# Window attention with an int8-quantized output: VectorE's order in a step, and how often the output's maximum is taken

### What is the reference?

```python
q, k, v = (to_heads(q), to_heads(k), to_heads(v))      # each was fq'd
attn = jnp.einsum('bhmc,bhnc->bhmn', q, k)
attn = fq(attn) + fq(bias, axis=0)[None]
attn = fq(attn)
attn = jax.nn.softmax(attn, axis=3)
out = jnp.einsum('bhmn,bhnc->bhmc', attn, v)
out = quant_linear(out, Wout, bout)                    # fq(out) @ fq(Wout, axis=0).T + bout
```

### What does the change do?

VectorE's order in a step was: logits, reciprocal, maxima, division, and in each fourth step a maximum over the 768 output values of the last four pairs (with a wait for the division just before it). It becomes: logits, reciprocal, the maximum over the 192 output values of the pair divided in the step before, division, maxima. The maximum is taken in every step, of one pair; `o_stat` and `o_run` grow from 4 to 16 columns, and one step is added at the end.

```diff
-LAG_A2, LAG_MX, LAG_L, LAG_E, LAG_PV, LAG_N = 1, 2, 3, 4, 6, 7
+LAG_A2, LAG_MX, LAG_L, LAG_E, LAG_PV, LAG_N, LAG_S = 1, 2, 3, 4, 6, 7, 8
...
-        ost = sb("o_stat", [P, UP // 4], F32)
-        orun = sb("o_run", [P, UP // 4], F32)
+        ost = sb("o_stat", [P, UP], F32)
+        orun = sb("o_run", [P, UP], F32)
...
-            for j in range(LAG_N):
+            for j in range(LAG_S):
                 step(TAIL + j, j, lambda lag: lag > j)
...
                     v.reciprocal(rec[:], po[:, 0:12 * H1].rearrange("p (x c) -> p x c", c=H1)[:, :, HD]).then_inc(recd, 1)
-                if stage(LAG_MX):
-                    m, r = n - LAG_MX, (l - LAG_MX) % 4
-                    dve.wait_ge(td, m + 1)
-                    if stage(LAG_MX + 4):
-                        dve.wait_ge(lgd, m - 3)
-                    v.tensor_reduce(nmx[r][:], pt[:, 0:5].rearrange("p c (w n) -> p c w n", w=2)[:, :, :, 0:N], AX.X, ALU.max,
-                                    negate=True).then_inc(mxd, 1)
+                if stage(LAG_S):
+                    m, lm = n - LAG_S, (l - LAG_S) % (2 * UP)
+                    k, j = lm // UP, lm % UP
+                    dve.wait_ge(nrm, m + 1)
+                    v.tensor_reduce(ost[:, j:j + 1], o[k][:, j], AX.XY, ALU.max, apply_absolute_value=True).then_inc(ch2, 1)
+                    if j == UP - 1:
+                        dve.wait_ge(ch2, (UP + 1) * unit_of(n, l) + UP)
+                        v.tensor_tensor(orun[:], orun[:], ost[:], ALU.max).then_inc(ch2, 1)
+                        dve.wait_ge(ch2, (UP + 1) * unit_of(n, l) + UP + 1)
+                        v.memset(mark[:], 0.0).then_inc(ostd, 1)
                 if stage(LAG_N):
...
                     v.tensor_tensor(dst, src, rr, ALU.mult).then_inc(nrm, 1)
-                if stage(LAG_N):
-                    m, lm = n - LAG_N, (l - LAG_N) % (2 * UP)
-                    k, j = lm // UP, lm % UP
-                    if j % 4 == 3:
-                        dve.wait_ge(nrm, m + 1)
-                        v.tensor_reduce(ost[:, j // 4:j // 4 + 1], o[k][:, j - 3:j + 1], AX.XYZ, ALU.max, apply_absolute_value=True).then_inc(ch2, 1)
-                    if j == UP - 1:
-                        dve.wait_ge(ch2, 5 * unit_of(n, l) + 4)
-                        v.tensor_tensor(orun[:], orun[:], ost[:], ALU.max).then_inc(ch2, 1)
-                        dve.wait_ge(ch2, 5 * unit_of(n, l) + 5)
-                        v.memset(mark[:], 0.0).then_inc(ostd, 1)
+                if stage(LAG_MX):
+                    m, r = n - LAG_MX, (l - LAG_MX) % 4
+                    dve.wait_ge(td, m + 1)
+                    if stage(LAG_MX + 4):
+                        dve.wait_ge(lgd, m - 3)
+                    v.tensor_reduce(nmx[r][:], pt[:, 0:5].rearrange("p c (w n) -> p c w n", w=2)[:, :, :, 0:N], AX.X, ALU.max,
+                                    negate=True).then_inc(mxd, 1)
 
             def unit_of(n, l):
 
-                m, lm = n - LAG_N, (l - LAG_N) % (2 * UP)
+                m, lm = n - LAG_S, (l - LAG_S) % (2 * UP)
                 return (m - lm) // UP + lm // UP
```

### What does the profiler show before the change?

The page is one execution under the profiler, slowest core; times in us unless marked ns, Lnnn a source line. Parts: engine busy times, 40 slices in busy tenths (PEclk is TensorE's granted clock), DMA queues, the critical chain, the costliest instruction groups (busy, mean ns, idle before and its releaser), DMA issues. The chain is left out here.

```text
span 5206.8 us, 116329 instructions
## 1 busy us (share of the span) xinstructions
PE 4047.9 (78%) x40394; PEld 2563.9 (49%) x40394; DVE 3995.9 (77%) x6728; ACT 3275.6 (63%) x5602; POOL 1512.0 (29%) x1844
## 2 busy tenths in 40 slices
PE   1687776775787878787746658998589999999999
PEld 1333544543566666666635534444245545455554
DVE  7797999999898989898855540000789999999985
ACT  0675777773788878888736653444456666666663
POOL 0201111111666656666533210000222222222210
PEclk9997778776899999999967779999689999999999
DMA  7773666664333333333257777887222222222222
GB/s 309 204 206 105 156 169 160 164 162 107 86 86 87 83 79 87 86 84 80 60 181 266 274 254 271 291 278 252 69 76 77 93 75 88 85 88 85 83 61 67
DMA packets 227947, 725.14 MB, mean 139 GB/s; under 512 B 30346, under 2 KB 128138, under 8 KB 206794
## 3 DMA queue, kind: packets, MB, share of 16 engines
q1 hardware_dynamic: 203402, 589.58, 38.7%
q0 software_dynamic: 24128, 130.26, 6.9%
HBM read 428.25 MB, written 291.50 MB: 138 GB/s over the span
## 5 line engine op out<-in xcount | busy, mean ns | idle before, releaser
L852 POOL TENSOR_TENSOR exp_lo<-exp,exp_hi 128x294 f16<-128x294 f32 x1024 | 780.6, 786 | 501.0 <-ACT exp_hi L923 498.2
L1614 PE MATMUL out_psum<-gelu_hi,w_parts 128*128 128x448 f16 x2016 | 605.1, 355 | 58.7 <-DVE w_parts L1790 31.4
L1650 ACT ACTIVATE gelu_pair<-h_psum,b_rows,w_unscale 128x448 f32<-128x448 f32 x448 | 324.5, 728 | 413.1 <-PE h_psum L1566 225.8
L929 ACT ACTIVATE attn_int<-p_psum,scalars 128x588 int8<-128x588 f32 x512 | 384.7, 751 | 278.7 <-PE p_psum L455 254.4
L948 DVE SCALAR_TENSOR_TENSOR logit_int<-attn_int,scalars,bias_products 128x588 f16<-128x588 int8 x512 | 504.7, 986 | 70.6 <-ACT attn_int L929 30.8
L1686 DVE BATCH_NORM_STATS2 ln_stats<-z_img 128x6 f32<-128x192 f32 x448 | 125.9, 344 | 558.2 <-DMA z_img<-zd 557.6
L894 PE MATMUL o_psum<-a_v,exp_hi 128*128 128x34 f16 x6144 | 382.9, 179 | 211.4 <-DVE a_o L972 198.5
L1350 PE MATMUL conv_psum<-c_in,toeplitz 128*128 128x448 f16 (+1 forms) x2304 | 467.5, 364 | 64.5 <-DMA dwb<-in_L_conv_dw_b_dram 64.5
L1566 PE MATMUL h_psum<-ln_parts_T,w_hi 128*128 128x448 f16 x2016 | 495.0, 355 | 17.2 <-DVE w_in L1749 15.4
L1614 PE MATMUL out_psum<-gelu_lo,w_parts 128*128 128x448 f16 x1344 | 475.6, 354 | 0.0
L894 PEld LDWEIGHTS o_psum<-a_v,exp_hi 128*128 128x128 f16 x6144 | 340.4, 96 | 270.7 <-issue 200.7
(11 more groups left out here) (313 smaller groups left out, 9721.0 us busy)
## 6 DMA issues: line engine op xcount, KB each, us to landing
k_diag<-kd SPq DMA_DIRECT2D x128, 384.0 KB, 5.1
toeplitz<-gd SPq DMA_DIRECT2D x48, 1024.0 KB, 16.9
yd<-y_out POOLq DMA_DIRECT2D x16, 2880.0 KB, 26.3
c_in<-yd SPq DMA_DIRECT2D x24, 1920.0 KB, 9.4
zd<-c_out POOLq DMA_DIRECT2D x24, 1792.0 KB, 14.0
z_img<-zd SPq DMA_DIRECT2D x16, 2688.0 KB, 9.3
x_chunk<-in_x_dram SPq DMA_DIRECT2D x12, 3136.0 KB, 10.5
x_img<-in_x_dram SPq DMA_DIRECT2D x16, 2352.0 KB, 15.9
```

The lines of the kernel that those rows point to most:

```text
L852: last = nc.gpsimd.tensor_tensor(el[r][:, :, 2 * a, 0:N], src[:, :, a], eh[r][:, :, 2 * a, 0:N], ALU.subtract)
L929: nc.scalar.activation(a1[l % 2][:].rearrange("p (g n) -> p g n", g=G), pp[:, 0:G, 0:HG * N], ACT.Copy, scale=col(s, CP)).then_inc(a1d, 1)
L1614: last = nc.tensor.matmul(po[:, t, 0:TCH], w, hx[:, f, cols], start=f == 0 and x == 0, stop=f == NF - 1 and x == len(steps) - 1)
L1650: nc.scalar.activation(h[y // 2 % 3][:, y % 2], ph[:, y % 3, 0:TCH], ACT.Gelu, scale=k1[:], bias=b1[:, f:f + 1]).then_inc(hd, 1)
```

### What were the times without the change?

| | |
|---|---|
| time, median of 3 runs | 5212.44 us (5204.4 to 5225.97) |
| the profiled execution's own time | 5209.07 us |
| its span | 5206.8 us |
| mean granted clock of TensorE | 0.903 |
| PE busy over the span | 78% |
| DVE busy over the span | 77% |
| ACT busy over the span | 63% |
| POOL busy over the span | 29% |
| in 2000 to 2200 us, within the attention: PE, DVE, ACT, POOL busy | 162.8, 178.4, 163.7, 120.0 us of 200 |
| granted clock in that stretch | 0.95 |

### What was predicted before the run?

The prediction took VectorE as attention's tightest engine, not quite full because of a ring through TensorE. It summed -88 + 31 to about -57 us and kept -45 us: likeliest 5167 us, range 5110 to 5235.

### Faster or slower?

The edit saved 2.5% of the run time.

| | before | after |
|---|---|---|
| time, median of 3 runs | 5212.44 us | 5094.31 us (5089.07 to 5095.38) |
| ratio of the times, 95% interval | 1 | 0.9754 (0.9731 to 0.9776) |
| span of the profiled execution | 5206.8 us | 5093.7 us |
| attention: first to last start of the logits | 1270.0 us | 1137.3 us |
| from there to the end | 2617.7 us | 2637.1 us |

(The ratio is taken from all the runs and by itself, 2.46%, would be 128 us.) The attention alone is 132.7 us shorter in the two profiles. Of that, 19.4 us came back later, most of it in one place: the stretch of ScalarE's `y_out` passes in the projection took 433 us before and 447 us after.

The account below looks back on a forecast made before the run.

Parts of the forecast that it names:

- Its rival: Attention: VectorE's waits only move to the logits while the maxima cost their full 61 us, 5270 us; chance of slower 0.19.
- the ring: Attention: division, values product, transposes, maxima, division; without maxima and transposes the values product starts about half a microsecond earlier.
- 88 us: Attention: gain claimed for taking the maxima out of the ring, from removed VectorE waits and added overlap.
- 58 us of waits: VectorE in attention: waits ahead of reciprocal, maxima and output maximum, 58 us over 512 steps, should mostly go.
- 30 us of overlap: VectorE in attention: maxima start 0.05 us after the reciprocal's end; neighbours without waits overlap by 0.08 us; perhaps 30 us.
- ScalarE's busy share: Logits' wait on ScalarE: part may go, but ScalarE is already four fifths busy, which limits this; no size given.
- the price of the output's maximum: VectorE in attention: 512 short maxima, 183 us against 122 us for 128 long, +61 us less some 30, entered as +31.
- The last step: Whole sum: about -57 us cut to -45 us, since removed waits partly come back elsewhere.
- A second rival: Attention, raised with the follow-up runs: VectorE's own work paced before; the even output maximum filling the reciprocal's pause counts; no chance given.

### Why the prediction had the right sign and the wrong size

The kernel became 118 us faster, by way of a shorter attention (1270.0 to 1137.3 us). The forecast said 45 us. Its rival, that VectorE's waits would only move to the logits and the kernel end slower, did not come: the wait ahead of the logits fell (64.0 to 35.9 us). Eight kernels, with the attention read from first to last start of the logits in each one's profile. Each has one profile, and the times of one kernel spread by 6 to 43 us, so differences of some 10 us between attentions mean little:

| order | output's maximum | time ratio to before | attention, us |
|---|---|---|---|
| maxima, then division | long, each fourth step (before) | 1 | 1270.0 |
| maxima, then division | 192 values each step | 0.9953 | 1257.6 |
| maxima, then division | one pair in 16 | 0.9872 | 1203.7 |
| division, then maxima | one pair in 16 | 0.9709 | 1111.0 |
| division, then maxima | 192 values each step, ahead of the division (after) | 0.9754 | 1137.3 |
| division, then maxima | 192 values each step, behind the maxima | 0.9829 | 1171.2 |
| division, then maxima | long, each fourth step, late, ahead of the division | 0.9804 | 1183.8 |
| division, then maxima | long, each fourth step, behind the maxima (order alone) | 0.9918 | 1225.3 |

**Main cause: the maxima left the ring.** The forecast said that division, values product, transposes and maxima form a ring, and that leaving the maxima out of it is worth 88 us: 58 us of waits and 30 us of overlap. With the output's maximum all but removed from both orders, the new one is faster by 92.7 us in the attention (1203.7 to 1111.0 us), about 85 us by the time ratios (1.63%). In the old order the distance between divisions stayed at a median of 2.19 us even with the maximum gone; in the new order it was 1.99 us. That this is a ring and not VectorE's own work shows when steps are sorted by how long their logits took. The table counts them over the timelines from 1380 to 2440 us and gives their number and the median from division to division in us. Steps with an output maximum are left out, in the kernel after, which has one in each, only those at the end of a unit:

| logits took | before | after | old order, one pair in 16 | new order, one pair in 16 |
|---|---|---|---|---|
| under 0.85 us | 130, 2.16 | 217, 1.93 | 73, 2.17 | 173, 1.93 |
| 0.85 to 1.15 us | 91, 2.16 | 158, 2.17 | 138, 2.16 | 221, 2.00 |
| over 1.15 us | 96, 2.27 | 66, 2.41 | 206, 2.27 | 55, 2.30 |

In the old order shorter logits save nothing below 2.16 us: another path paces. In the new order the step follows the logits: VectorE's own work paces.

So the mechanism was right, and the size of that term (88 us forecast, 92.7 us measured) was right in part by luck. Between the two kernels with one pair in 16 the table shows 0.24 us a step where the logits are short and no gain where they took over 1.15 us. And the logits' recorded time fell from 557.8 to 489.1 us between these two, as fewer of them were drawn out beside GpSimd's work (in no profile did one without GpSimd beside it take over 0.84 us); the forecast had held that unchanged. With the old order's shares of short and long logits the order would have been worth some 40 to 55 us (estimate, from the medians and the means of those steps). Why the shares changed is open.

**Where the 88 us were looked for was partly wrong.** The waits ahead of the maxima and of the output's maximum did go. The wait ahead of the reciprocal did not: 28.9 us over 455 steps before, 31.6 us over some 490 after. The logits' wait fell instead, from 64.0 to 35.9 us. It had been the largest of the waits, so the ring that the forecast named was only one of two: the second goes from the division over the values product, the transposes, the product of q and k and ScalarE's rounding to the logits, and through the maxima to a division two steps on. The forecast had called that wait limited by ScalarE's busy share; in the trace, the rounding it waits for starts behind a product that TensorE issues after the values product, so it hung on the division too. TensorE's wait for the division fell from 151.0 to 56.4 us.

**The step that failed: the price of the output's maximum.** The forecast added 31 us: 192 values at 357 ns make 61 us more than the long maxima, less 30 us of overlap. The runs put it at minus 40 us. Removing the output's maximum in all but one pair of 16 gives 66.3 us of attention in the old order (1270.0 less 1203.7) and 26.3 us in the new (1137.3 less 1111.0). Together with the order's 92.7 us this is the 132.7 us of the attention; by time ratios, 1.28% less 0.45% is 0.83%, 43 us, with an interval of some 30 us to either side. These differences, too, hold what the logits gained or lost: in the old order they took 53.1 us more in all once the maximum was gone (504.7 to 557.8 us). Three things were mis-sized:

- The short maximum takes 290 ns between the reciprocal and the division, not 357 (behind the maxima it was recorded at 342). The estimate drew a line through a 4-element instruction of another kind, recorded at 163 ns; the line through the maxima of 192 and 768 values (290 and 953 ns) would give 74 ns there (estimate).
- Most of it fills a pause. Where nothing stands between the reciprocal and the division, they start 0.26 us apart; with the maximum between them the reciprocal and the maximum start 0.14 us apart, the maximum and the division 0.21 us. So the maximum adds some 0.09 us, not 0.29. The forecast did not see this pause, which the new order alone would have opened. With the same every-step maximum put behind the maxima, the pause stays empty, and the kernel is 0.75% (39 us) slower than the kernel after.
- One long instruction in each fourth step is dear once VectorE paces: behind the maxima it costs the attention 114.3 us (1225.3 less 1111.0), nearly its whole 120.7 us of recorded time; short and even at the same place 60.2 us (1171.2 less 1111.0). The 60.2 us are not the short one's price alone: its own recorded time was 174.9 us, and the logits took 50.6 us less in all (489.1 to 438.5 us).

**The last step failed too.** From 57 us (88 less 31) the forecast kept 45 us, since removed waits "partly come back elsewhere". In the attention as a whole they did not: it fell by 132.7 us, more than the forecast's 88 us of gains.

**A second rival falls.** It said that VectorE's own work paced the kernel before, and that an evenly taken maximum makes the gain. The every-step maximum in the old order brought only 0.5%, while the new order with the long maximum, taken a step late between the reciprocal and the division, gained 2.0%. But the two parts are not additive: 0.8% for the order alone and 0.5% for the every-step maximum alone, 2.5% together. While the ring paces, evening VectorE's step gains little; with the ring open, the long fourth step costs what the ring had hidden.

What stays open is how the evenness works. In the new order with the long output maxima last in the step the logits took 984 ns and the values product's matmuls waited 47.4 us for GpSimd; with short ones at the same place the logits took 857 ns, and no such wait stands in the profile. How long the logits run beside GpSimd thus changes with VectorE's order and its output maximum, but no run fixes that phase by itself.

### What carries over to other kernels?

When an engine looks full but waits in the timeline recur at the same link, trace the lap through the other engines: take off the lap what does not have to be on it, even if the engine's work stays the same. A dependent pair of instructions on one engine leaves a pause, and a short independent instruction put there costs little; the same work in one long piece, outside the pause, costs its full length once that engine paces. Price an added instruction from start-to-start distances in the timeline where it will stand, not from recorded durations.

### What did the runs show of the hardware?

- VectorE starts an instruction that waits for nothing 0.08 us before the recorded end of the one ahead (reciprocal to maximum: 0.14 us from start to start at 0.22 us of duration). Where it needs the one ahead (reciprocal to division), it starts 0.03 us after that end (0.26 us). The Trainium skill, page "VectorE: DVE Perf Modes", section "The DRAIN you can't avoid", reports that for a row of copies a semaphore after each costs nothing extra. Here an instruction that waits for the one just ahead started 0.12 us later than one that doesn't, and the measurement decides for this case.
- The logits took 0.82 to 0.83 us where GpSimd's `exp_lo` did not run, and up to 1.40 us beside it. Over the eight kernels, whose logits instruction is the same and which differ only in VectorE's order and its output maximum, the mean went from 857 to 1090 ns. The Trainium skill, page "SBUF — State Buffer", section "SBUF: two separate sides", says that a VectorE instruction with two SBUF inputs and a GpSimd instruction that reads SBUF lock each other out; the traces agree in kind, but no run here takes the lock apart.
